# The opening of a fused attention and feed-forward kernel: weights loaded group by group instead of in quarters of all groups

## The chip, the cores and the metric

The kernel runs on all 8 cores of one Trainium2 chip. Each pair of cores works on one of four batches; each core of a pair has 16 of the 32 query heads (8 of the 16 key and value heads). The metric is the device time of the slowest core in microseconds; lower is better.

## The reference

Shapes: x is 4 x 2048 x 4096, all float32. The reference, cut to what matters:

```python
xn = _layernorm(x, axis=-1)
q = (xn @ Wq.T + bq)...   # 32 heads of 128
k = (xn @ Wk.T + bk)...   # 16 heads of 128
v = (xn @ Wv.T + bv)...   # 16 heads of 128
w = softmax(causal(q k^T / sqrt(32)))
s = w v                                        # attention
base = xn @ base_W.T
probs = softmax(xn @ router_W.T); top 2 of 8 experts, renormalised
inc = ((xn lora_A_e) * weight_e) lora_B_e, summed over experts
g = silu(base + 2 * inc)
return x + s * g
```

## The kernel before

Each core keeps its whole batch of x, transposed and in bf16, in SBUF: `xn` is 128 partitions x 4 blocks of 512 tokens x 32 chunks of 128 channels x 512. x and the weights arrive as float32 and are cast to bf16 by the transfer; sizes below are those in SBUF, so that a quarter of a block of x (8 chunks) is 1 MiB, and the weights of one group (one head's K, V, or one of two Q) are 1 MiB too. A projection tile such as `("K", 0, ts)` (head pair 0, block ts) is 32 matmuls of 128x512 into one PSUM bank, cut into four pieces k = 0..3 of 8 matmuls (`proj_piece`, L550; the matmul is L566).

The opening treats head pair 0. It cannot wait for the layer norm, so it projects the raw x and corrects afterwards: TensorE collects sums of x and of its squares per token (`statistics`, L587, L595 and L599; e = 0..7 takes four chunks each), then their means (`means`, L603, L607 and L608). ScalarE makes the squares (`squares`, L954, L959), which need two buffers. `weight_rows` (L610, L616) sums each weight group over channels; VectorE copies the result (`row_out`, L770), `weight_sums` (L631, L636) finishes them, and VectorE copies these (`sums_out`, L775). Each projection is then multiplied by the inverse deviation (L821) and shifted by mean times weight sum, a row that ScalarE writes (`shift_row`, L982) and VectorE adds (L829); this add frees the PSUM bank. Next VectorE normalises x of the block in place, in 16 operations (`normalise`, L783 and L786), 13 of them ahead of the next block's work.

The order of TensorE in the opening is written by hand. In block 0, quarter k of x and quarter k of all four groups (tensor `w0`) are used together: a piece of K, of V, of the first Q and of the second Q, with the two statistics between, and the weight rows of that quarter. In blocks 1 to 3, lists `todo` and `after` say which piece comes when and after which piece each statistics comes. `FIRST_BANKS` gives each tile its bank: block 1's K and V have new banks (the V bank also held weight rows and sums), its two Qs take those of K and V of block 0. `PREV` makes piece 0 of a tile wait until the bank is free.

After the opening come the small low-rank projections (L643), the router (L690), and then `ORDER`, a list made by a planner ahead of the run, which interleaves projections of the next heads, base pieces (L578), scores (L732), and products (L746) to the end. All loads of x and weights stand on the queue of GpSimd, in program order: x and `w0` in turn for block 0, x of blocks 1 to 3, the low-rank weights (L1058) and the router's. Then weights of the next head pair go into `wr[0]` and `wr[1]` (the first and second quarter of `ws`; `load_ring`, L1037) and base weights into the other half (`load_base`, L1044), each as soon as TensorE's count of pieces, `pj_mm`, says that what lay there has been used.

Of the kernel before, what the change touches and what calls it, by code (L numbers as in the profile page):

```python
# [124 lines left out]
NFIRST = 10  # L125

# [300 lines left out]
def build_program():  # L427
# [4 lines left out]
    w0 = nc.dram_tensor("w0", [4, 128, 4096], F32, kind="ExternalInput")  # L432
# [16 lines left out]
    with ExitStack() as stack:  # L449
# [57 lines left out]
        for n in (["const_in", "cast_in", "konst_set", "sq_done", "sq_used", "p32_v", "p32_s", "mean_mm",  # L507
                   "ln_row", "ln_act", "xn_op", "row_bf", "wsel_set", "wrow_mm", "wrow_ev", "wsum_mm", "wsum_ev",
                   "scaled", "shift_done", "lg_mm", "lg_ev", "gate_v", "gate_s", "mid_mm", "mid_done",
                   "pj_mm", "kvq_free", "s_mm", "masked", "max_done", "exp_done", "t_mm", "t_ev", "o_mm",  # L510
                   "sum_done", "rcp_done", "o_ev", "th_done", "g_done", "lb_in", "v_in"] + ["t_in%d" % n for n in range(NT)]
                  + ["xin%d" % n for n in range(16)]
                  + ["wr%d_in%d" % (r, k) for r in range(2) for k in range(4)]
                  + ["w0_in%d" % k for k in range(4)]
                  + ["wf_in0", "wf_in1", "la_in0", "la_in1"]
                  + ["x_add%d" % n for n in range(G)]
                  + ["out_st%d" % n for n in range(G)]):
            sem[n] = en(nc.semaphore(n))
# [23 lines left out]
        def tensor_program(E):  # L542
# [7 lines left out]
            def proj_piece(tile, k):  # L550

                ts, dst = tile[2], banks[BANK[tile]]
                if tile[1] == 0:
                    g = {"K": 0, "V": 1}[tile[0]] if tile[0] != "Q" else 2 + tile[3]
                    w, insem, need = ws[:, 4096 * k + 1024 * g - 1024 * k:], sem["w0_in%d" % k], 16
                else:
                    n = ring_no(tile)
                    w, insem, need = wr[n % 2], sem["wr%d_in%d" % (n % 2, k)], 16 * (n // 2)
                E.wait_ge(insem, need)
                if tile[1] == 0:  # L560
                    E.wait_ge(sem["xin%d" % (4 * ts + k)], 16)
                if k == 0:
                    wait_bank(PREV[tile])
                chunks = ring_chunks(k) if tile[1] > 0 else range(8 * k, 8 * k + 8)
                for no, ch in enumerate(chunks):
                    m = nc.tensor.matmul(dst[:, :], w[:, 128 * ch:128 * ch + 128], xn[:, ts, ch, :],  # L566
                                         start=(k == 0 and no == 0), stop=(k == 3 and no == 7))
                m.then_inc(sem["pj_mm"], 1)
# [18 lines left out]
            def statistics(ts, e):  # L587
# [5 lines left out]
                E.wait_ge(sem["xin%d" % (4 * ts + e // 2)], 16)  # L593
# [16 lines left out]
            def weight_rows(k):  # L610

                E.wait_ge(sem["w0_in%d" % k], 16)
                for m in (2 * k, 2 * k + 1):
                    for g in range(4):
                        w = ws[:, 4096 * k + 1024 * g + 512 * (m % 2):4096 * k + 1024 * g + 512 * (m % 2) + 512]
# [15 lines left out]
            def weight_sums(n):  # L631

                E.wait_ge(sem["wrow_ev"], n + 1)
# [13 lines left out]
            for k in range(4):  # L647
                proj_piece(("K", 0, 0), k)
                statistics(0, 2 * k)
                proj_piece(("V", 0, 0), k)  # L650
                statistics(0, 2 * k + 1)
                proj_piece(("Q", 0, 0, 0), k)
                if k == 3:
                    means(0)
                proj_piece(("Q", 0, 0, 1), k)
                weight_rows(k)
            E.wait_ge(sem["wsel_set"], 6)
            weight_sums(0)
            after = {1: {1: [0], 3: [1], 5: [2], 7: [3], 8: [4], 9: [5], 11: [6, 7]},
                     2: {4 + e: [e] for e in range(8)},  # L660
                     3: {4 + e: [e] for e in range(8)}}
            for ts in range(1, 4):
                kv, qq = (("K", 0, ts), ("V", 0, ts)), (("Q", 0, ts, 0), ("Q", 0, ts, 1))
                todo = [(tile, k) for pair in (kv, qq) for k in (0, 1) for tile in pair]
                todo += [(tile, k) for k in (2, 3) for tile in kv + qq]
                for no, (tile, k) in enumerate(todo):
                    if ts == 1 and no == 1:
                        E.wait_ge(sem["wsum_ev"], 1)
# [83 lines left out]
        def vector_program(E):  # L752
# [35 lines left out]
            for ts in range(4):  # L788
# [27 lines left out]
                for g, dst in enumerate([kT[0][:, block(ts)], vT[:, :], qT[0][:, block(ts)], qT[1][:, block(ts)]]):  # L816
                    n = 4 * ts + g
                    E.wait_ge(sem["pj_mm"], 16 * ts + 13 + g)
# [110 lines left out]
        def scalar_program(E):  # L929
# [24 lines left out]
            def squares(ts, e):  # L954
                n = 8 * ts + e
                E.wait_ge(sem["xin%d" % (n // 2)], 16)
# [31 lines left out]
            for ts in range(4):  # L988
                partials(ts)
                inverse_root(ts)  # L990
                if ts == 0:
                    E.wait_ge(sem["wsum_ev"], 1)
# [6 lines left out]
                if ts < 3:  # L999
                    for e in range(2 if ts > 0 else 0, 8):  # L1000
                        squares(ts + 1, e)
# [32 lines left out]
        def gpsimd_program(E):  # L1034
# [16 lines left out]
            for k in range(4):  # L1051
                load_x(0, k)
                E.dma_start(ws[:, 4096 * k:4096 * k + 4096], w0[k, :, :]).then_inc(sem["w0_in%d" % k], 16)
            for ts in range(1, 4):
                for q in range(4):
                    load_x(ts, q)
# [3 lines left out]
            E.wait_ge(sem["pj_mm"], 48 + 7)  # L1060
# [5 lines left out]
            E.wait_ge(sem["pj_mm"], ENDS[("Q", 0, 3, 1)] + 1)  # L1066
            for k in range(8):
                load_base(0, k)
# [95 lines left out]
def _host_prep(inputs):  # L1164
# [18 lines left out]
    for h in range(2):  # L1183
# [6 lines left out]
            w0=np.stack([np.concatenate([_group(groups[g])[:, 1024 * k:1024 * k + 1024] for g in (0, 8, 16, 24)], 1)  # L1190
                         for k in range(4)]).astype(np.float32),
# [28 lines left out]
```

## Time and profile before

| | us |
|---|---|
| median of 3 runs | 1735.77 |
| lowest and highest | 1734.1 and 2002.56 |
| profiled execution | 1734.36 |
| its slowest core, first to last instruction (the span) | 1732.8 |
| spans of the other cores | 1721.5 to 1730.8 |

The profile is of one execution on its slowest core, core 6. Its page gives the busy time of each engine, the chain that ended last, and the groups of instructions; further views of the trace list the waits and the instructions in order of time. Times in a timeline are microseconds from the start of the span. In this program TensorE reads both operands from SBUF, so each of its waits is for data, for a free bank or for a result of another engine. The highest of the three runs, 2002.56, was disturbed and is not compared with.

### The profile page before, as it was taken

What the parts mean: (1) busy time and instruction counts of PE and PEld (TensorE: products, weight loads), DVE (VectorE), ACT (ScalarE), POOL (GpSimd) and SP (SyncE); (2) the same over time, 40 slices, a digit from 0 to 9 for tenths busy, and PEclk for the clock granted to TensorE, in tenths of its full rate; (3) what the DMA queues carried; (4) which work ended last, traced back from release to release, by engine and by line L of the source; (5) the groups of instructions that cost most, each with busy time, mean ns of one, the idle gap of its engine ahead of it and who ended that gap; (6) DMA issues with size and microseconds to landing.
All of it is one profiled execution on the core that took longest, in us unless ns stands there. A gap on an engine that the chain in (4) does not pass through costs nothing.

```text
span 1732.8 us, 35498 instructions; the slowest of 8 cores (1721.5 to 1732.8 us)
## 1 busy us (share of the span) xinstructions
PE 1659.0 (96%) x11598; PEld 1022.8 (59%) x11784; DVE 734.2 (42%) x1671; ACT 553.7 (32%) x1072; POOL 259.6 (15%) x339
## 2 busy tenths in 40 slices
PE   4799999999999999999999999999999999999987
PEld 1333466665666566656666466665666566665666
DVE  0478744544343334333434334343434333333454
ACT  2355123333332232332232323232323223223433
POOL 2001101112111210130111211111111211112001
PEclk9999999999999999999999999999999999999999
DMA  9995526969665965696756956669655967669557
GB/s 152 173 173 68 60 44 97 117 98 133 100 87 89 132 95 86 100 123 91 111 87 88 138 90 93 95 101 121 99 85 90 135 86 106 89 87 143 87 91 120
DMA packets 443390, 180.24 MB, mean 104 GB/s; under 512 B 316368, under 2 KB 440400, under 8 KB 440656
## 3 DMA queue, kind: packets, MB, share of 16 engines
q0 software_dynamic: 115824, 85.55, 39.0%
q1 hardware_dynamic: 327392, 92.42, 32.2%
q8 instruction: 104, 1.70, 0.4%
q14 instruction: 70, 0.57, 0.1%
HBM read 154.35 MB, written 16.78 MB: 99 GB/s over the span
## 4 chain that ended last, share of the span: by engine, by line
PE 87%; DMA 7%; issue 3%; DVE 2%; ACT 1%; SPq 0%; another core or an unknown queue 0%; POOL 0%; DVEq 0%; ACTq 0%; POOLq 0%
PE pj L566 42%; PE pj L578 25%; PE Ob L746 6%; PE S L732 6%; DMA pp<-pp 4%; DMA ws<-w 2%; PE S L643 2%; PE S L566 1%; PE Ob L566 1%; DMA out<-gt 1%; PE pj L584 1%; DVE negm L897 1%; PE S L595 1%; ACT pp L1018 0%; SPq L1121 0%
## 5 line engine op out<-in xcount | busy, mean ns | idle before, releaser
L566 PE MATMUL pj<-xn,ws 128*128 128x512 bf16 x3755 | 868.5, 380 | 33.9 <-DMA ws<-w 27.8
L566 PEld LDWEIGHTS pj<-xn,ws 128*128 128x128 bf16 x3872 | 371.6, 98 | 445.7 <-issue 41.7
L1018 ACT ACTIVATE pp<-S,negm 128x1024 bf16<-128x1024 f32 (+2 forms) x378 | 323.5, 859 | 683.6 <-DVE negm L901 356.2
L578 PE MATMUL pj<-ws,xn 128*128 128x256 bf16 x4096 | 479.8, 273 | 2.5 <-DVE gt L907 2.4
L578 PEld LDWEIGHTS pj<-ws,xn 128*128 128x128 bf16 x4096 | 397.2, 98 | 67.1 <-issue 5.5
L897 DVE TENSOR_REDUCE negm<-S 128x1 f32<-128x1024 f32 (+2 forms) x378 | 342.1, 907 | 183.3 <-PE S L732 149.1
L1086 POOL DMA_DIRECT2D gt<-xsel x128 | 110.6, 864 | 838.5 <-DVE gt L925 729.4
L925 DVE SCALAR_TENSOR_TENSOR gt<-Ob,rcp,gt 128x128 f32<-128x128 f32 x256 | 89.8, 351 | 279.0 <-PE Ob L746 244.6
L746 PE MATMUL Ob<-vt,pp 128*128 128x128 bf16 x2176 | 164.6, 220 | 16.0 <-DVE gt L925 8.6
L746 PEld LDWEIGHTS Ob<-vt,pp 128*128 128x128 bf16 x2176 | 141.6, 98 | 62.5 <-issue 25.9
L907 DVE SCALAR_TENSOR_TENSOR gt<-gt,pj 128x256 f32<-128x256 f32 x128 | 53.9, 421 | 272.5 <-ACT gt L1028 272.4
L1037 POOL DMA_DIRECT2D ws<-wkqv x112 | 86.1, 770 | 554.3 <-PE pj L566 469.2
L732 PE MATMUL S<-kT,qT 128*128 128x512 bf16 (+3 forms) x569 | 147.9, 346 | 8.6 <-ACT pp L1018 5.4
L895 DVE TENSOR_TENSOR S<-S,maskn 128x128 f32<-128x128 f32 x224 | 65.9, 294 | 126.4 <-PE S L732 125.8
L1028 ACT ACTIVATE gt<-pj 128x256 f32<-128x256 f32 x128 | 48.9, 382 | 157.4 <-PE pj L584 118.6
L732 PEld LDWEIGHTS S<-kT,qT 128*128 128x128 bf16 x628 | 58.7, 98 | 49.6 <-issue 6.6
L959 ACT ACTIVATE pp<-xn 128x2048 bf16<-128x2048 bf16 x32 | 60.4, 1906 | 49.6 <-DMA xn<-xb 36.9
L1018 ACT ACTIVATION_READ_ACCUMULATOR pp<-S,negm 128x1 f32 x378 | 74.1, 196 | 0.0
L950 ACT ACTIVATE qT<-pj,bq 128x512 bf16<-128x512 f32 x56 | 38.5, 687 | 102.8 <-PE pj L566 74.6
L1044 POOL DMA_DIRECT2D ws<-wf x64 | 48.6, 767 | 64.1 <-PE pj L566 23.9
L920 DVE RECIPROCAL rcp<-rsum 128x1 f32<-128x1 f32 x256 | 40.8, 159 | 13.9 <-DVE rsum L916 0.9
L584 PE MATMUL pj<-lB,midgT 128*128 128x256 bf16 x128 | 34.9, 273 | 0.0
(115 smaller groups left out, 477.5 us busy)
## 6 DMA issues: line engine op xcount, KB each, us to landing
ws<-wkqv POOLq DMA_DIRECT2D x112, 256.0 KB, 5.0
xn<-xb POOLq DMA_DIRECT2D x16, 1024.0 KB, 75.9
ws<-wf POOLq DMA_DIRECT2D x64, 256.0 KB, 8.2
gt<-xsel POOLq DMA_DIRECT2D x128, 128.0 KB, 4.3
out<-gt SPq DMA_DIRECT2D x128, 128.0 KB, 2.1
pp<-pp SPq DMA_TRANSPOSE x384, 3.8
ws<-w POOLq DMA_DIRECT2D x4, 1024.0 KB, 34.0
kT<-wkqv POOLq DMA_DIRECT2D x1, 512.0 KB, 121.7
```

What stands on the lines that cost most here:

```text
L566: m = nc.tensor.matmul(dst[:, :], w[:, 128 * ch:128 * ch + 128], xn[:, ts, ch, :], start=(k == 0 and no == 0), stop=(k == 3 and no == 7))
L578: m = nc.tensor.matmul(dst, xn[:, tb // 4, ch, 128 * (tb % 4):128 * (tb % 4) + 128], wfs[:, 256 * ch:256 * ch + 256], start=(ch == 0), sto ...
L732: m = nc.tensor.matmul(slot[:, k - k0:e - k0], qT[j][:, 128 * qb:128 * qb + 128], kT[i % 2][:, k:e], start=True, stop=not (mask and e == k1))
L746: m = nc.tensor.matmul(Ob[:, 0:128], probs_t(n, k0, k1)[:, k - k0:k - k0 + 128], vt[i % 2][:, k:k + 128], start=(k == 0), stop=(k == 128 * ...
L895: nc.vector.tensor_add(diag, diag, maskn[:, :]).then_inc(sem["masked"], 1)
L897: nc.vector.tensor_reduce(negm[:, c + h:c + h + 1], row, AX.X, ALU.max, negate=True).then_inc(sem["max_done"], 1)
L907: nc.vector.scalar_tensor_tensor(gslot[f % G], gslot[f % G], 1.0, pj[BANK[it[1]]][:, 0:256], ALU.add, ALU.mult).then_inc(sem["g_done"], 1)
L925: nc.vector.scalar_tensor_tensor(gj, Ob[:, 0:128], rcp[:, s % NR:s % NR + 1], gj, ALU.mult, ALU.mult).then_inc(sem["o_ev"], 1)
L959: nc.scalar.activation(sqb[n % 2], xn[:, ts, 4 * e:4 * e + 4, :], AF.Square).then_inc(sem["sq_done"], 1)
L1018: nc.scalar.activation(probs(n, k0, k1), scores(n)[:, 0:k1 - k0], AF.Exp, bias=negm[:, top:top + 1], scale=1.0, accum_out=rsum[:, c + h:c ...
L1037: E.dma_start(wr[n % 2].rearrange(pairs, m=4, k=4)[:, k], wkqv[group].rearrange(pairs, m=4, k=4)[:, k]).then_inc(sem["wr%d_in%d" % (n % 2, ...
L1086: E.dma_start(gslot[f % G], xsel[i, 128 * qb:128 * qb + 128, :], accum_op=ALU.add).then_inc(sem["x_add%d" % (f % G)], 16)
```

## The change

The four groups of block 0 are loaded one after the other instead of in quarters of all. Block 0's x comes first, with K's weights in two halves in between, then V's and the two Qs' in halves. x quarters 0 and 3 of block 0 and quarter 0 of block 1 come in halves too, each with its own semaphore, so that matmuls, sums and squares can begin on half a quarter. TensorE works through block 0 tile by tile, K with all statistics, then V (the means after its second piece), then the Qs; the weight rows come at the end, and their sums after K's first piece of block 1. Block 1 goes round K, V, Q, Q quarter by quarter, with the statistics in four pairs; block 2 stays; block 3 goes tile by tile, with its statistics one piece earlier. ScalarE makes the first two squares of block 1 before it waits for the weight sums. With the groups in order in `ws`, the next weights are loaded after each group's last use in block 3.

```diff
+IN_HALVES = (0, 3, 4)
...
-                    w, insem, need = ws[:, 4096 * k + 1024 * g - 1024 * k:], sem["w0_in%d" % k], 16
+                    w, insem, need = ws[:, 4096 * g:4096 * g + 4096], sem["w0_in%d" % (2 * g + k // 2)], 16
...
                 for no, ch in enumerate(chunks):
+                    if tile[1] == 0 and no == 4 and 4 * ts + k in IN_HALVES:
+                        E.wait_ge(sem["xin_b%d" % (4 * ts + k)], 16)
...
             def weight_rows(k):
 
-                E.wait_ge(sem["w0_in%d" % k], 16)
+                for g in range(4):
+                    E.wait_ge(sem["w0_in%d" % (2 * g + k // 2)], 16)
...
             def weight_sums(n):
 
+                if n == 0:
+                    E.wait_ge(sem["wsel_set"], 6)
...
             for k in range(4):
                 proj_piece(("K", 0, 0), k)
                 statistics(0, 2 * k)
-                proj_piece(("V", 0, 0), k)
                 statistics(0, 2 * k + 1)
-                proj_piece(("Q", 0, 0, 0), k)
-                if k == 3:
-                    means(0)
-                proj_piece(("Q", 0, 0, 1), k)
-                weight_rows(k)
-            E.wait_ge(sem["wsel_set"], 6)
-            weight_sums(0)
-            after = {1: {1: [0], 3: [1], 5: [2], 7: [3], 8: [4], 9: [5], 11: [6, 7]},
+            for tile in (("V", 0, 0), ("Q", 0, 0, 0), ("Q", 0, 0, 1)):
+                for k in range(4):
+                    proj_piece(tile, k)
+                    if tile[0] == "V" and k == 1:
+                        means(0)
+                    if tile == ("Q", 0, 0, 1) and k == 1:
+                        weight_rows(0)
+                        weight_rows(1)
+            weight_rows(2)
+            weight_rows(3)
+            after = {1: {1: [0, 1], 5: [2, 3], 9: [4, 5], 12: [6, 7]},
                      2: {4 + e: [e] for e in range(8)},
-                     3: {4 + e: [e] for e in range(8)}}
+                     3: {3 + e: [e] for e in range(8)}}
             for ts in range(1, 4):
                 kv, qq = (("K", 0, ts), ("V", 0, ts)), (("Q", 0, ts, 0), ("Q", 0, ts, 1))
-                todo = [(tile, k) for pair in (kv, qq) for k in (0, 1) for tile in pair]
-                todo += [(tile, k) for k in (2, 3) for tile in kv + qq]
+                if ts == 1:
+                    todo = [(tile, k) for k in range(4) for tile in kv + qq]
+                elif ts == 2:
+                    todo = [(tile, k) for pair in (kv, qq) for k in (0, 1) for tile in pair]
+                    todo += [(tile, k) for k in (2, 3) for tile in kv + qq]
+                else:
+                    todo = [(tile, k) for tile in kv + qq for k in range(4)]
                 for no, (tile, k) in enumerate(todo):
                     if ts == 1 and no == 1:
+                        weight_sums(0)
                         E.wait_ge(sem["wsum_ev"], 1)
...
-                    E.wait_ge(sem["pj_mm"], 16 * ts + 13 + g)
+                    E.wait_ge(sem["pj_mm"], 16 * ts + (4 * g + 4 if ts in (0, 3) else 13 + g))
...
                 inverse_root(ts)
                 if ts == 0:
+                    squares(1, 0)
+                    squares(1, 1)
                     E.wait_ge(sem["wsum_ev"], 1)
...
-                    for e in range(2 if ts > 0 else 0, 8):
+                    for e in range(2, 8):
...
-            for k in range(4):
-                load_x(0, k)
-                E.dma_start(ws[:, 4096 * k:4096 * k + 4096], w0[k, :, :]).then_inc(sem["w0_in%d" % k], 16)
-            for ts in range(1, 4):
-                for q in range(4):
-                    load_x(ts, q)
+            def load_x_half(ts, q, h):
+                c0 = 8 * q + 4 * h
+                E.dma_start(xn[:, ts, c0:c0 + 4, :],
+                            xb[ts, :, c0:c0 + 4, :]).then_inc(sem["xin%s%d" % (("", "_b")[h], 4 * ts + q)], 16)
+
+            def load_first(g, h):
+                E.dma_start(ws[:, 4096 * g + 2048 * h:4096 * g + 2048 * h + 2048],
+                            wkqv[8 * g, :, 2048 * h:2048 * h + 2048]).then_inc(sem["w0_in%d" % (2 * g + h)], 16)
+
+            load_x_half(0, 0, 0)
+            load_first(0, 0)
+            load_x_half(0, 0, 1)
+            load_x(0, 1)
+            load_first(0, 1)
+            load_x(0, 2)
+            load_x_half(0, 3, 0)
+            load_x_half(0, 3, 1)
+            for g in range(1, 4):
+                for h in range(2):
+                    load_first(g, h)
+            load_x_half(1, 0, 0)
+            load_x_half(1, 0, 1)
+            for n in range(5, 16):
+                load_x(n // 4, n % 4)
...
-            E.wait_ge(sem["pj_mm"], 48 + 7)
+            E.wait_ge(sem["pj_mm"], 48 + 4)
             for k in range(4):
                 load_ring(2, 1, k)
             E.wait_ge(sem["pj_mm"], 48 + 8)
             for k in range(4):
                 load_ring(3, 9, k)
-            E.wait_ge(sem["pj_mm"], ENDS[("Q", 0, 3, 1)] + 1)
-            for k in range(8):
+            E.wait_ge(sem["pj_mm"], 48 + 12)
+            for k in range(4):
+                load_base(0, k)
+            E.wait_ge(sem["pj_mm"], 48 + 16)
+            for k in range(4, 8):
                 load_base(0, k)
```

## Rows read from the trace of the kernel before

**Rows 1.** The page: busy time by engine (1) and the chain (4).

```profile
PE 1659.0 (96%) x11598; PEld 1022.8 (59%) x11784; DVE 734.2 (42%) x1671; ACT 553.7 (32%) x1072; POOL 259.6 (15%) x339
...
PE 87%; DMA 7%; issue 3%; DVE 2%; ACT 1%; SPq 0%; another core or an unknown queue 0%; POOL 0%; DVEq 0%; ACTq 0%; POOLq 0%
```

**Rows 2.** Waits of TensorE, whole span: us in total, times, longest us.

```profile
PE pj L566 <- DMA ws<-w: 27.8, 4, 19.8
...
PE Ob L746 <- DMA pp<-pp: 7.2, 12, 1.3
```

**Rows 3.** Timeline, TensorE: start us, us, what, count [idle before <-releaser].

```profile
44.50 1.67 PE L566 MATMUL pj<-xn,ws 128*128 128x512 bf16 x7 [3.65 <-DMA ws<-w]
...
56.75 3.05 PE L566 MATMUL pj<-xn,ws 128*128 128x512 bf16 x7 [3.54 <-DMA ws<-w]
...
64.39 1.02 PE L607 MATMUL S<-gt 128*128 128x512 f32 x2
...
66.10 1.89 PE L566 MATMUL Ob<-xn,ws 128*128 128x512 bf16 x7
67.92 0.62 PE L616 MATMUL S<-ws,ones 128*32 128x512 bf16 x8
69.94 1.03 PE L636 MATMUL S<-rsum,pp 128*128 128x4 f32 x8 [1.40 <-DVE pp L770]
70.82 3.61 PE L566 MATMUL S<-xn,ws 128*128 128x512 bf16 x16
...
78.09 0.40 PE L599 MATMUL S<-pp,ones 128*32 128x512 bf16 x4 [3.32 <-ACT pp L959]
...
99.05 0.40 PE L595 MATMUL S<-xn,ones 128*32 128x512 bf16 x4
...
100.03 3.63 PE L566 MATMUL S<-xn,ws 128*128 128x512 bf16 x16
103.49 1.02 PE L607 MATMUL S<-gt 128*128 128x512 f32 x2
```

**Rows 4.** Timeline, ScalarE.

```profile
12.63 3.71 ACT L959 ACTIVATE pp<-xn 128x2048 bf16<-128x2048 bf16 x2 [10.29 <-DMA xn<-xb]
...
76.05 5.50 ACT L959 ACTIVATE pp<-xn 128x2048 bf16<-128x2048 bf16 x3
```

**Rows 5.** DMA issues: what, queue, count, KB each, median us to landing.

```profile
kT<-wkqv POOLq DMA_DIRECT2D x1, 512.0 KB, 121.7
vt<-wkqv POOLq DMA_DIRECT2D x1, 512.0 KB, 124.2
```

**Rows 6.** Timeline, GpSimd: when these two were issued.

```profile
12.18 0.70 POOL L1058 DMA_DIRECT2D kT<-wkqv  x1
12.70 0.71 POOL L1058 DMA_DIRECT2D vt<-wkqv  x1
```

**Rows 7.** Timeline, VectorE.

```profile
71.07 0.16 DVE L775 COPY negm<-S 128x4 f32<-128x4 f32 x1 [1.28 <-PE S L636]
...
72.88 0.69 DVE L829 TENSOR_TENSOR kT<-gt 128x512 bf16<-128x512 f32 x1 [0.41 <-ACT gt L982]
...
74.54 0.69 DVE L829 TENSOR_TENSOR vT<-gt,midgT 128x512 bf16<-128x512 f32 x1 [0.17 <-ACT gt L982]
...
94.14 1.22 DVE L783 TENSOR_TENSOR xn<-xn,midgT 128x2048 bf16<-128x2048 bf16 x1
```

**Rows 8.** Timeline, TensorE of core 4.

```profile
77.15 0.62 PE L599 MATMUL S<-pp,ones 128*32 128x512 bf16 x4 [3.33 <-ACT pp L959]
...
105.30 1.02 PE L607 MATMUL S<-gt 128*128 128x512 f32 x2
```

**Rows 9.** Spans and mean granted clock by core.

```profile
core 4: 1727.7 us, clock 0.993
```

**Rows 10.** Line L1037, the ring's transfers behind block 3: durations, starts, landing.

```profile
L1037 POOL DMA_DIRECT2D ws<-wkqv x8: 742/742/755, 157.3 to 162.5; - x8
...
DMA to landing us min/median/max: 5.0/11.2/14.7
```

More of the change, by code:

```diff
@@ L431, in build_program @@
     wkqv = nc.dram_tensor("wkqv", [33, 128, 4096], F32, kind="ExternalInput")
-    w0 = nc.dram_tensor("w0", [4, 128, 4096], F32, kind="ExternalInput")
     wf = nc.dram_tensor("wf", [NH, 128, 8192], F32, kind="ExternalInput")
@@ L513, in build_program @@
                   + ["wr%d_in%d" % (r, k) for r in range(2) for k in range(4)]
-                  + ["w0_in%d" % k for k in range(4)]
+                  + ["w0_in%d" % k for k in range(8)]
+                  + ["xin_b%d" % n for n in IN_HALVES]
                   + ["wf_in0", "wf_in1", "la_in0", "la_in1"]
@@ L592, in statistics @@
                     E.wait_ge(sem["ln_row"], 5 * (ts - 1) + 3)
-                E.wait_ge(sem["xin%d" % (4 * ts + e // 2)], 16)
+                E.wait_ge(sem["xin%s%d" % ("_b" if e % 2 and n // 2 in IN_HALVES else "", n // 2)], 16)
                 for c in range(4):
@@ L610, in weight_rows @@
             def weight_rows(k):
-                E.wait_ge(sem["w0_in%d" % k], 16)
+                for g in range(4):
+                    E.wait_ge(sem["w0_in%d" % (2 * g + k // 2)], 16)
                 for m in (2 * k, 2 * k + 1):
                     for g in range(4):
-                        w = ws[:, 4096 * k + 1024 * g + 512 * (m % 2):4096 * k + 1024 * g + 512 * (m % 2) + 512]
+                        w = ws[:, 4096 * g + 512 * m:4096 * g + 512 * m + 512]
                         mm = nc.tensor.matmul(banks[5][32 * g:32 * g + 32, :], ones[:, :], w, start=(m == 0), stop=(m == 7))
@@ L955, in squares @@
                 n = 8 * ts + e
-                E.wait_ge(sem["xin%d" % (n // 2)], 16)
+                E.wait_ge(sem["xin%s%d" % ("_b" if e % 2 and n // 2 in IN_HALVES else "", n // 2)], 16)
                 if n >= 2:
@@ L1189, in _host_prep @@
             wkqv=np.stack([_group(g) for g in groups] + [lAg]).astype(np.float32),
-            w0=np.stack([np.concatenate([_group(groups[g])[:, 1024 * k:1024 * k + 1024] for g in (0, 8, 16, 24)], 1)
-                         for k in range(4)]).astype(np.float32),
             wf=np.stack([_group(bW[c]) for c in cols]).astype(np.float32),
```

## The prediction, made before the changed kernel was run

> **What bounds the kernel now.** I read the page first. TensorE is busy 96% of the span, and the chain that ended last is 87% TensorE and 7% DMA [rows 1]. So a microsecond counts only if TensorE stands idle for it. Next I read the waits of TensorE over the whole span: the pieces of L566 waited four times for `ws<-w`, 27.8 us together, the longest 19.8 us from the start. The rest are many short ones in the body, such as 12 waits of L746 for a transposed tile, 7.2 us in all [rows 2]. The timeline of TensorE then shows what the change can touch: waits before pieces (3.65 us at 44.50, 3.54 at 56.75), 1.40 us for the copied weight row at 69.94, and 3.32 us at 78.09 for ScalarE's first square of block 1 [rows 3]. The reader should see why each occurs. Piece k needs quarter k of x and a transfer holding quarter k of all four weight groups, so the last fourth of the work begins when the eighth MiB has landed. The square is late because ScalarE takes it up (76.05) only after four shift rows, though its x came long before [rows 3, 4].
>
> Everything is counted to one mark, the start of the means of block 1 (L607), 103.49 us now [rows 3]. Behind it the order by blocks hardly changes and no piece waited for data, so what is won at the mark should reach the end.
>
> **Landing times.** The transfers of one queue land one after another. The first MiB (x) was there at 12.63 [rows 4], the second at 19.8 [rows 2], the eighth at 56.75 [rows 3]: (56.75 - 19.8) / 6 = 6.16 us per MiB. The new order is cut into halves. Those I price like two half-MiB transfers that stand at the end of the same queue: issued at 12.18 and 12.70, landed after 121.7 and 124.2 us, so at 133.9 and 136.9, 3.0 us apart [rows 5, 6]; half of 6.16 is 3.08. The issue takes 0.5 us each, hidden by that. So 19.8 + 6.16 x (MiB - 2) gives: x quarter 1 (2.5 MiB) 22.9, K's second half (3) 26.0, x quarter 2 (4) 32.1, the halves of quarter 3 (4.5, 5) 35.2 and 38.3, V's halves (5.5, 6) 41.4 and 44.4, Q's four halves 47.5, 50.6, 53.7 and 56.75, x quarter 0 of block 1 (8.5, 9) 59.8 and 62.9.
>
> **The K stage.** K's four pieces, at 1.73 us (two in 103.49 - 100.03 = 3.46, [rows 3]), each follow a landing and are done before the next, at half the clock too (3.5 us against 6). A square takes 5.50 / 3 = 1.83 us [rows 4]: the last starts at 38.3 and ends at 40.1, and its statistics end near 40.7. V starts at 41.4. The stage costs nothing beyond its landings.
>
> **From V on TensorE is the bound.** Its own work sets the time if every half is there: V's second half is wanted at 41.4 + 3.5 + 1.7 = 46.6 (landed 44.4), Q's at 50.1, 53.5, 57.0 and some 61.7 (landed 47.5, 50.6, 53.7, 56.75). Slack is 2.2 us at least. The sum:
> - V and both Qs: 12 pieces x 1.73 = 20.8.
> - Means of block 0: 66.10 - 64.39 = 1.7 [rows 3].
> - Four weight rows at 0.62 = 2.5 [rows 3]. Block 0 ends at 41.4 + 25.0 = 66.4, against 68.54 now.
> - K's first piece of block 1: 68.1. It now covers the copy of the weight row, so the 1.40 us wait goes.
> - Weight sums, which the next piece must now wait for instead of running on behind another: VectorE's copy started 71.07 - 69.94 = 1.13 after them and took 0.16 [rows 3, 7]; with a little for the signal 1.4 us. On to 69.5. Of these, 0.88 (70.82 - 69.94) was spent before too.
> - 13 more pieces, 22.5, and four pairs of statistics at 100.03 - 99.05 = 0.98, 3.9 [rows 3]: the mark at 95.9, 7.6 us earlier.
>
> For the 3.32 us stall to vanish, two squares must precede it. They start on 59.8 and 62.9 and end by 64.8, and ScalarE's inverse root is long done. Without the move they would come after the shift rows, 5.0 us (76.05 - 71.07) after the copy, about 74.2, while TensorE wants the first at 71.2: the stall would be some 5 us.
>
> **What lies behind the moved waits.** VectorE now stands in order at the copy of the weight row until 66.4, so the scaled K and V of block 0 leave their banks late. K was out at 73.57 and V at 75.23, that is 2.5 and 4.2 us after the copy of the sums at 71.07 [rows 7]; now 71.7 and 73.4. Block 1 goes to Q after one piece of K and V, and wants those banks at 72.2 and 73.9: free by half a microsecond each. A late copy costs what exceeds that. The thirteen normalisings ended at 95.36, 24.3 after the same copy [rows 7]; now 93.5, while the last statistics end at 94.2: the copy of the sums (0.69) fits under V's last piece with 0.7 us to spare. Bound for both covers gone: 0 to 1.5 us; I take 0, since each fits by these rows.
>
> Squares 2 and 3 of block 1 end 5.0 + 3.7 after the copy, 77.9, wanted at 79.1. Block 2 keeps its order. In block 3 the first statistics come one piece (1.7 us) sooner, behind means that are four pieces back; the bound is 0 to 1.7, and I take 0. The earlier weight loads behind block 3, ring and base, go out as their readers end, into a queue that is empty then; no piece there waited for them, so they gain nothing.
>
> **The clock.** It could fall where TensorE idles. On this core a gap of 3.65 us left it up and one of 3.54 brought it down: the seven matmuls at 56.75 took 3.05 us against 1.67 at 44.50, a loss of 1.4 us [rows 3]. Core 4 shows the upper bound: from its squares' stall at 77.15 to its mark at 105.30 it took 28.15 us, core 6 from 78.09 only 25.40: 2.75 us more at the lower level [rows 3, 8]. The K stage has four gaps of a few us, then near-steady work from 32; whether V finds 2.4 or 1.2 GHz is open. Below nothing is excluded. I take 1.0 us of 0 to 2.75.
>
> The Trainium skill (TensorE: Matmul & The Clock Gate, HAM oscillation) says that work shorter than the wait for its data falls back to the low clock with each piece. The row at 56.75 agrees, the one at 44.50 doesn't. By the rule the K stage runs at the low clock throughout, and V begins there. That is the second rival.
>
> **The sum.** 7.6 - 1.0 = 6.6 us. The span of 1732.8 becomes 1726.2. The profiled execution took 1734.36, 1.6 more than its span: 1727.8. The median shown is 1735.77, 1.4 above it, which gives 1729.2. I say 1728.5.
>
> **Rivals.**
> *The gain doesn't reach the end.* Core 4 reached its mark 1.8 us later than core 6 and ended 5.1 us earlier (1727.7 against the span of 1732.8) [rows 3, 8, 9]; so the body makes more difference between cores than the opening. Against it: waits in the body are short and relative to TensorE's own progress (7.2 us in 12) [rows 2]. It would give 1735.
> *A low clock at V.* 2.75 us instead of 1.0, and half of the 1.5 us of VectorE's covers: 1728.5 + 1.75 + 0.75 = 1731.
> *Halves move slowly.* This ends on the other side. The ring's quarter-MiB transfers, in short rows, started at 157.3 to 162.5 and landed after 5.0 to 14.7 us: seven in 177.2 - 162.3 = 14.9, 2.13 us per quarter MiB, 4.26 for a half [rows 10], 1.18 over 3.08. Seven halves come up to V's first: it lands at 49.7, Q's last two (12 halves) at 66.7 and 70.9. TensorE then ends block 0 at 66.7 + 2 x 3.46 + 4 x 0.62 = 76.1 rather than 66.4: 9.7 us lost against 6.6 won, 1728.5 + 9.7 = 1738. It decides once each half costs over some 0.9 us more, as the eleventh half, 11 times that late, has 3.3 us of slack. Against it stands the pair at 3.0 us [rows 5, 6], of the same row length as these halves.
> The Trainium skill (DMA: Bandwidth & Descriptors, Rules for kernel authors) wants at least 1 MiB per DMA. The pair above does not bear out a loss at half that size.
>
> **How the numbers follow.** Forecast (a gain of 5 to 9 us at the end) 0.62; low clock or a lost cover 0.15; gain lost in the body 0.15; slow halves 0.05; something unseen 0.03. My range is 1722 to 1735: it holds the first two, most of the third, and the forecast's own 1725 to 1731. Over 2% is 35 us, about what a measurement of this kernel can tell from no change; the waits of the opening are 27.8 + 3.3 + 1.4 = 32.5 us and most of that is the first landing. Faster by more 0.01, within 0.98, slower 0.01.
>
> **What would show each step.** V's first piece at 41 to 42; pieces waiting for `xn<-xb` instead of `ws<-w` in the K stage and for nothing from V on; no wait for ACT at the statistics of block 1, and about 0.5 us before V's first piece of that block; the mark at 96 to 97; spans of all cores about 6 us shorter. I would be wrong if halves landed further apart than 3.1 us, if Q's pieces of block 1 waited for VectorE, or if the mark moved and the end did not.

## The result and the profile after

The changed kernel took 1727.38 us (median of 6 runs, 1725.84 to 1731.24) against 1737.64 for the kernel before in the same session: a ratio of 0.9952, 95% interval 0.9933 to 0.9971. By the 2% bound that is the same time; the interval lies below 1. Forecast was 1728.5. Disturbed executions, such as the one of 2002.56 before (without it the median before is 1736.44), are left out of the ratios and of all means below. The profiled execution took 1726.75, with a span of 1725.2 against 1732.8.

The page of the changed kernel, busy time and chain, answers to [rows 1]:

```profile
PE 1670.6 (97%) x11784; PEld 1024.7 (59%) x11784; DVE 734.2 (43%) x1671; ACT 553.0 (32%) x1072; POOL 263.0 (15%) x346
...
PE 88%; DMA 7%; issue 1%; DVE 1%; ACT 1%; SPq 1%; POOL 0%; DVEq 0%; ACTq 0%; POOLq 0%
```

TensorE still bounds the kernel. Its waits over the whole span (us in total, times, longest) answer to [rows 2]:

```profile
PE pj L569 <- DMA ws<-wkqv: 14.0, 2, 13.2
PE Ob L760 <- DMA pp<-pp: 8.9, 9, 1.9
PE pj L569 <- DMA xn<-xb: 8.8, 4, 3.5
...
PE S L569 <- DVE negm L789: 0.6, 1, 0.6
PE S L602 <- ACT pp L973: 0.3, 1, 0.3
```

The pieces waited 14.0 + 8.8 = 22.8 us for data, against 27.8. The 3.3 us for block 1's first square is gone; the 0.3 us left for ScalarE is at the last square of block 0. The 1.4 us for the copy of the weight row is gone too; instead the first V piece of block 1 waits 0.6 us for the copied sums. These waits of the opening add up to 23.7 against 32.5: 8.8 us less idle, while the mark came 7.3 us earlier. In part the waits are shorter only because TensorE was busy longer: in the K stage its matmuls run at the lower clock and fill time in which it would else wait. The timeline of TensorE shows it (start us, us, what [idle before]; it answers to [rows 3]):

```profile
13.18 1.86 PE L569 MATMUL pj<-xn,ws 128*128 128x512 bf16 x4 [13.18 <-DMA ws<-wkqv]
16.39 1.87 PE L569 MATMUL pj<-xn,ws 128*128 128x512 bf16 x4 [1.35 <-DMA xn<-xb]
...
22.95 3.57 PE L569 MATMUL pj<-xn,ws 128*128 128x512 bf16 x8 [2.86 <-DMA xn<-xb]
...
31.81 3.43 PE L569 MATMUL pj<-xn,ws 128*128 128x512 bf16 x8 [3.50 <-DMA xn<-xb]
35.17 0.40 PE L598 MATMUL S<-xn,ones 128*32 128x512 bf16 x4
...
38.22 1.02 PE L569 MATMUL pj<-xn,ws 128*128 128x512 bf16 x4 [1.04 <-DMA xn<-xb]
...
41.51 3.61 PE L569 MATMUL pj<-xn,ws 128*128 128x512 bf16 x16 [0.83 <-DMA ws<-wkqv]
44.95 1.02 PE L610 MATMUL S<-gt 128*128 128x512 f32 x2
...
66.09 1.90 PE L569 MATMUL S<-xn,ws 128*128 128x512 bf16 x8
67.83 0.95 PE L642 MATMUL S<-rsum,pp 128*128 128x4 f32 x8
69.41 1.89 PE L569 MATMUL S<-xn,ws 128*128 128x512 bf16 x8 [0.63 <-DVE negm L789]
...
72.20 3.63 PE L569 MATMUL pj<-xn,ws 128*128 128x512 bf16 x16
...
96.19 1.02 PE L610 MATMUL S<-gt 128*128 128x512 f32 x2
```

Read it from the bottom. The mark is at 96.19 instead of 103.49. V began at 41.51 and from there nothing but the 0.63 us at the weight sums interrupts TensorE; the view of its waits between 70 and 230 us is empty. Each piece of K follows a landing. ScalarE's first two squares of block 1:

```profile
59.18 1.91 ACT L973 ACTIVATE pp<-xn 128x2048 bf16<-128x2048 bf16 x1 [7.89 <-DMA xn<-xb]
62.47 1.91 ACT L973 ACTIVATE pp<-xn 128x2048 bf16<-128x2048 bf16 x1 [1.38 <-DMA xn<-xb]
```

They end at 64.4, well ahead of the first statistics of block 1, at 71.2. VectorE, against [rows 7]:

```profile
68.89 0.16 DVE L789 COPY negm<-S 128x4 f32<-128x4 f32 x1 [1.92 <-PE S L642]
...
70.71 0.69 DVE L843 TENSOR_TENSOR kT<-gt 128x512 bf16<-128x512 f32 x1 [0.41 <-ACT gt L996]
...
94.71 0.69 DVE L809 COPY gt<-S 128x512 f32<-128x512 f32 x1 [1.54 <-PE S L602]
```

K's bank was free at 71.40 (70.71 + 0.69), 0.8 us before the first Q of block 1 took it at 72.20, and the copy of the sums ended at 95.40, 0.8 us before the means at 96.19. Both covers held, by little.

### The profile page after: what moved, and what is told of

It reads as the page before. It is cut to its first block, busy times and chain, and to the rows that moved or that the text cites. A ratio compares the mean times of both kernels' runs of the same rounds, so it can differ in the third digit from the quotient of the medians.

```text
span 1725.2 us, 35716 instructions; the slowest of 8 cores (1713.8 to 1725.2 us)
## 1 busy us (share of the span) xinstructions
PE 1670.6 (97%) x11784; PEld 1024.7 (59%) x11784; DVE 734.2 (43%) x1671; ACT 553.0 (32%) x1072; POOL 263.0 (15%) x346
## 4 chain that ended last, share of the span: by engine, by line
PE 88%; DMA 7%; issue 1%; DVE 1%; ACT 1%; SPq 1%; POOL 0%; DVEq 0%; ACTq 0%; POOLq 0%
PE pj L569 43%; PE pj L581 25%; PE Ob L760 6%; PE S L746 6%; DMA pp<-pp 5%; DMA ws<-wkqv 2%; PE S L569 2%; PE S L649 2%; PE Ob L569 1%; PE pj L587 1%; DVE negm L911 1%; ACT pp L1034 1%; DMA out<-gt 1%; SPq L1158 1%; PE S L598 0%
## 5 line engine op out<-in xcount | busy, mean ns | idle before, releaser
L569 PE MATMUL pj<-xn,ws 128*128 128x512 bf16 x3872 | 887.7, 381 | 22.8 <-DMA ws<-wkqv 14.0
L746 PE MATMUL S<-kT,qT 128*128 128x512 bf16 (+1 forms) x628 | 159.8, 349 | 4.5 <-ACT pp L1034 4.5
L1044 ACT ACTIVATE gt<-pj 128x256 f32<-128x256 f32 x128 | 48.8, 381 | 155.6 <-PE pj L587 119.9
L934 DVE RECIPROCAL rcp<-rsum 128x1 f32<-128x1 f32 x256 | 40.7, 159 | 13.9 <-DVE rsum L930 0.9
```

Source lines behind the costliest of these rows:

```text
L746: m = nc.tensor.matmul(slot[:, k - k0:e - k0], qT[j][:, 128 * qb:128 * qb + 128], kT[i % 2][:, k:e], start=True, stop=not (mask and e == k1))
```

## The experiments

Two numbers are compared in each: the mark (start of the means of block 1, mean over the 8 cores of the profiled execution), and the mean span of the cores, averaged over the executions of the run. The latter is worked out from the span of every core that each result lists. It is steadier than the time of the slowest core: a single core's span scatters by some 5 us between executions of one kernel (standard deviation), the mean over 8 cores by 0.8 to 2.8 us. There are 5 to 11 executions of each kernel, so the error of a mean span is 0.3 to 0.7 us (1.0 for "before, squares early"). Each group of four ran on one chip; chips differ by some us, so only kernels of a group are compared in us. Group 2 has no run of the changed kernel, so there the end can be set only against the kernel before. The kernel before has its mark at 103.4, in its one profiled execution; it has no trace in the groups. The marks too scatter with the landing of the loads: the means of block 0 of the changed kernel start at 45.0, 45.4 and 45.8 in its three traces. From there to the mark it takes 51.23 us in all three. That stretch is given below where it says more than the mark.

| kernel | group | mark | mean span (the kernel before in that group) | ratio to before, 95% interval |
|---|---|---|---|---|
| changed, again | 1 | 96.7 | 1724.4 (1732.5) | 0.9943, 0.9917 to 0.9969 |
| 12 weight rows more | 1 | 102.2 | 1729.7 | 0.9971, 0.9953 to 0.9988 |
| squares late | 1 | 105.2 | 1732.4 | 0.9978, 0.9948 to 1.0008 |
| before, squares early | 1 | 101.5 | 1728.9 | 0.9968, 0.9947 to 0.9990 |
| loads by halves of all groups | 2 | 95.7 | 1719.1 (1726.7) | 0.9937, 0.9918 to 0.9955 |
| x whole | 2 | 97.2 | 1719.9 | 0.9966, 0.9948 to 0.9984 |
| K stage filled | 2 | 96.3 | 1721.3 | 0.9966, 0.9953 to 0.9979 |
| blocks 1 and 3 as before | 2 | 96.8 | 1720.3 | 0.9963, 0.9950 to 0.9977 |
| changed, a third time | 3 | 97.0 | 1724.0 (1731.4) | 0.9943, 0.9919 to 0.9967 |
| halves of all groups, filled | 3 | 94.7 | 1724.3 | 0.9957, 0.9940 to 0.9974 |
| statistics between | 3 | 96.3 | 1725.0 | 0.9954, 0.9926 to 0.9983 |
| halves of all groups, again | 3 | 96.7 | 1723.9 | 0.9937, 0.9906 to 0.9968 |

**Does the end follow the mark?** The changed kernel again, with no edit:

> The changed kernel once more, as the yardstick for the runs beside it. Its opening came 7.2 us earlier at the mark (start of the means of block 1, mean of the cores 96.2 against 103.4), its spans only 5.6 us shorter in the mean of the cores. Theory (what is won at the mark reaches the end): ratio to before 0.9945 to 0.9965, mark at 96 on every core, mean span behind the mark within 1.5 us of the kernel before's. Rival (the body gives part of it back): ratio above 0.997 and a body behind the mark that is again 1.6 us or more longer.

Mark 96.7, mean span 1724.4 against 1732.5 and ratio 0.9943: 6.8 us at the mark, 8.2 at the end. The third pair, in group 3:

> The changed kernel beside the next three, as their yardstick. Mark at 96 to 97.5 on every core, mean span of the cores 6 to 8 us below that of the kernel before (5.6 and 8.2 us in the two pairs so far).

Mark 97.0, mean span 7.3 us shorter. Together with the first session (spans 5.6 us shorter in the mean of one profiled execution each) the gain behind the mark scatters on both sides of what the mark shows; the 1.6 us that seemed to be given back was not there again.

The traces say the same right behind the mark: from it to the means of block 2 TensorE takes 34.6 us in the mean of the cores, in the kernel before, in the changed one and in every variant.

Then the opening was lengthened by twelve weight rows whose result nobody needs:

```diff
             weight_rows(2)
-            weight_rows(3)
+            weight_rows(3, False)
+            for r in range(3):
+                for k in range(4):
+                    weight_rows(k, r == 2)
```

> The changed kernel with 12 weight rows more at the end of block 0 (their result is thrown away and made again): 12 x 0.49 = 5.9 us more of TensorE's work, nothing else. Theory (the end follows the mark one for one): mark at 102.1, time 5.9 us above the changed kernel. Rival (the body sets the end and absorbs the opening): mark at 102.1, time within 2 us of the changed kernel.

The timeline of TensorE of this kernel, the rows at the end of block 0 (weight rows 0 and 1 stand earlier):

```profile
66.42 6.29 PE L620 MATMUL S<-ws,ones 128*32 128x512 bf16 x112
72.64 1.90 PE L569 MATMUL S<-xn,ws 128*128 128x512 bf16 x8
```

112 matmuls instead of 16. The mark came 5.6 us later than the changed kernel's (102.2 - 96.7, unrounded 5.56) and the mean span grew by 1729.7 - 1724.4 = 5.4. From the means of block 0 to the mark it is 5.25 us more (56.48 against 51.23); the other 0.3 us of the mark is a later landing. Time spent in the opening reaches the end one for one within the error. The rival that the body absorbs it falls.

**What carries the gain?** The squares put back, the load order kept:

```diff
                 if ts == 0:
-                    squares(1, 0)
-                    squares(1, 1)
                     E.wait_ge(sem["wsum_ev"], 1)
...
-                    for e in range(2, 8):
+                    for e in range(2 if ts > 0 else 0, 8):
```

> The changed kernel with the first two squares of block 1 back behind ScalarE's four shift rows. Theory (they are needed ahead): TensorE waits for ScalarE at the first two statistics of block 1, about 4.3 + 1.6 us; the mark comes 5.9 us later, at 102, and with a fall of the clock up to 2.7 us later still; time 6 to 8 us above the changed kernel, so nearly all of the gain is gone. Rival (the load order alone carries the gain): time within 2 us of the changed kernel.

Timeline of TensorE of this kernel (its slowest core, 2):

```profile
76.81 0.62 PE L602 MATMUL S<-pp,ones 128*32 128x512 bf16 x4 [4.28 <-ACT pp L973]
...
78.61 0.62 PE L602 MATMUL S<-pp,ones 128*32 128x512 bf16 x4 [0.76 <-ACT pp L973]
79.16 5.78 PE L569 MATMUL pj<-xn,ws 128*128 128x512 bf16 x16
```

A wait of 4.28 us came as expected, the second was shorter (0.76), as the first matmuls after it ran slow; and the clock fell: 16 matmuls took 5.78 us, against 3.63 at 72.20 in the changed kernel. The mark came 8.5 us later (105.2), 8.2 of it behind the means of block 0 (59.40 us against 51.23), the mean span grew by 8.1, and the kernel before is no longer beaten clearly. So the load order without the early squares is worth nothing that can be measured: what it wins up to block 1 it waits away there.

The other half alone, the kernel before with the squares moved:

```diff
                 if ts == 0:
+                    squares(1, 0)
+                    squares(1, 1)
                     E.wait_ge(sem["wsum_ev"], 1)
...
-                    for e in range(2 if ts > 0 else 0, 8):
+                    for e in range(2, 8):
```

> The kernel before, with only the two squares of block 1 moved ahead of the wait for the weight sums. Theory: the stall of 1.6 to 3.3 us at its first statistics of block 1 goes, with the fall of the clock that followed it on some cores; mark at 99.5 to 100.3 on all cores; time 3 to 4 us below the kernel before. Rival (the two squares push the shift rows back by 3.7 us and TensorE then waits for the banks of block 0): mark where it was, time unchanged.

The mean span fell by 1732.5 - 1728.9 = 3.7 us (from unrounded values), as expected, with an error of 1.1. The mark came to 101.5 in the mean, not 100: the cores lie between 99.7 and 103.9. Most of that lateness stands ahead of the edit: the means of block 0 start at 65.0 here and at 63.6 in the kernel before. From them to the mark it takes 36.4 us against 39.8, 3.4 us less. On core 3, its slowest, no wait for ScalarE is left, but the clock is low at the start of block 1:

```profile
70.58 1.03 PE L636 MATMUL S<-rsum,pp 128*128 128x4 f32 x8 [1.40 <-DVE pp L770]
71.47 5.30 PE L566 MATMUL S<-xn,ws 128*128 128x512 bf16 x16
```

The 1.40 us wait is still there, and 5.30 us for 16 matmuls instead of 3.61 [rows 3]. Squares alone give 3.7 us, the rest of the change without them about nothing, both together 8.2 in the same group: the two parts need each other.

**The K stage and the clock.** Eight matmuls of no use behind each of the first three pairs of statistics:

```diff
                 statistics(0, 2 * k + 1)
+                if k < 3:
+                    for _ in range(8):
+                        nc.tensor.matmul(banks[5], ws[:, 0:128], ws[:, 0:512], start=True, stop=True)
```

> The changed kernel with 8 matmuls of no use (128x512, result thrown away) behind each of the first three pairs of statistics of the K stage, to fill the waits for x. Theory (the K stage follows its landings even at 1.2 GHz, and the clock is back before V): granted clock 2.4 GHz from about 20 us on, V still at 41.5, mark within 0.3 us of the changed kernel. Rival (the low clock in the K stage costs time): V and the mark 1 us or more earlier.

Timeline of TensorE of this kernel:

```profile
20.28 2.38 PE L659 MATMUL S<-ws 128*128 128x512 bf16 x8
22.49 1.89 PE L569 MATMUL pj<-xn,ws 128*128 128x512 bf16 x8
...
31.59 3.52 PE L569 MATMUL pj<-xn,ws 128*128 128x512 bf16 x8 [3.03 <-DMA xn<-xb]
...
41.24 3.61 PE L569 MATMUL pj<-xn,ws 128*128 128x512 bf16 x16 [0.61 <-DMA ws<-wkqv]
```

K's second piece ran in 1.89 us instead of 3.57, so the filling did raise the clock there, though it fell once more over the 3.03 us wait before the third (3.52). The expectation of a high clock throughout missed. What it was meant to test held: the start of V's stage did not move (the means of block 0 at 45.06 in the mean of the cores, 44.99 in the changed kernel), and the mark is 96.3, with 51.23 us between the two in both kernels. The low clock in the K stage costs nothing there.

**Whole quarters of x.**

```diff
-IN_HALVES = (0, 3, 4)
+IN_HALVES = ()
...
-            load_x_half(0, 0, 0)
+            load_x(0, 0)
             load_first(0, 0)
-            load_x_half(0, 0, 1)
...
-            load_x_half(0, 3, 0)
-            load_x_half(0, 3, 1)
+            load_x(0, 3)
...
-            load_x_half(1, 0, 0)
-            load_x_half(1, 0, 1)
+            load_x(1, 0)
```

> The changed kernel with quarters 0 and 3 of x in block 0 and quarter 0 in block 1 loaded whole instead of in halves. Theory: the last quarter lands at the same 38.2, but both its squares then follow: the last statistics end at 42.3 and V begins there instead of at 41.5; mark 0.8 us later, time within 1.5 us of the changed kernel. Rival (small transfers are slow, whole ones land sooner): V starts at 41.5 or earlier and the mark is not later.

On the profile's core the quarter landed at 37.8, its two squares ran to 41.5 (both are in the first row), and TensorE waited for the second:

```profile
37.80 3.71 ACT L973 ACTIVATE pp<-xn 128x2048 bf16<-128x2048 bf16 x2 [2.07 <-DMA xn<-xb]
...
41.65 0.40 PE L602 MATMUL S<-pp,ones 128*32 128x512 bf16 x4 [1.18 <-ACT pp L973]
42.10 3.61 PE L569 MATMUL pj<-xn,ws 128*128 128x512 bf16 x16
```

V at 42.10, mark 97.2, 0.2 to 1.0 us later than the marks of the changed kernel (96.2, 96.7 and 97.0). From the means of block 0 to the mark it is 51.23 us as in the changed kernel, so whatever halves give lies ahead of V. They are not slower and help by no more than a microsecond.

**Blocks 1 and 3.** The orders of the kernel before in both, with the three waits of the loads set to the last readers (13, 14 and 15 instead of 4, 8 and 12):

```diff
-            after = {1: {1: [0, 1], 5: [2, 3], 9: [4, 5], 12: [6, 7]},
+            after = {1: {1: [0], 3: [1], 5: [2], 7: [3], 8: [4], 9: [5], 11: [6, 7]},
...
-                     3: {3 + e: [e] for e in range(8)}}
+                     3: {4 + e: [e] for e in range(8)}}
```

> The changed kernel with the orders of blocks 1 and 3 as in the kernel before (statistics of block 1 one by one, block 3 by halves of pairs), the loads behind block 3 waiting for the last readers. Theory (these parts are worth next to nothing): statistics one by one take 0.65 us each where a pair takes 0.98, so the mark comes 0.5 to 0.8 us later; block 3 the same; time within 1.5 us of the changed kernel. Rival (the new order of block 1 is what avoids waits for x or for banks): TensorE waits in block 1, mark over 1.5 us later.

Mark 96.8, and TensorE waits between 60 and 230 us for nothing but the same 0.6 us at the weight sums. From the means of block 0 to the mark it takes 51.89 us instead of 51.23: the new order of block 1 is worth 0.66 us, within the 0.5 to 0.8 that were expected. What block 3's is worth at the end the spans don't tell, as the group has no changed kernel; there is no wait there that it removes.

**Can the opening be shorter?** Loads: x quarters 0 and 1 with the first halves of all four groups, x quarters 2 and 3, then the second halves:

```diff
             load_x(0, 1)
-            load_first(0, 1)
+            for g in range(1, 4):
+                load_first(g, 0)
             load_x(0, 2)
             load_x_half(0, 3, 0)
             load_x_half(0, 3, 1)
-            for g in range(1, 4):
-                for h in range(2):
-                    load_first(g, h)
+            for g in range(4):
+                load_first(g, 1)
...
                     if ts == 1 and no == 1:
                         weight_sums(0)
+                        statistics(1, 0)
+                        statistics(1, 1)
                         E.wait_ge(sem["wsum_ev"], 1)
```

The rest of the edit, not shown, brings TensorE's order in line: pieces 0 and 1 of all tiles, then statistics 4 to 7, then pieces 2 and 3 of all.

> The changed kernel with its loads re-ordered: quarters 0 and 1 of x with the first halves of all four groups, then quarters 2 and 3, then the second halves; TensorE works in that order, and the first two statistics of block 1 stand between the weight sums and the wait for them. By the landing times (6.16 us per MiB) 8 pieces can be done by 36 us instead of 2, and from K's second half at 47.5 TensorE is the bound: 47.5 + 8 x 1.73 + 1.7 + 1.0 = 64.0 for the end of block 0 against 66.1, and 0.6 less at the sums. Theory (landings and TensorE's own work set the mark): mark at 93.5, 2.7 us ahead of the changed kernel, time 2 to 3 us below it. Rival (banks of block 0 come free too late for block 1's Q, as VectorE starts with the sums): mark no more than 1.5 us ahead, with TensorE waiting for VectorE at piece 0 of both Qs.

The mark was 95.7, not 93.5. Timeline of TensorE of its core 4, and below it the granted clock there in two stretches (stretch, its length, PE busy and its instructions, clock, DMA share, GB/s):

```profile
41.93 0.40 PE L602 MATMUL S<-pp,ones 128*32 128x512 bf16 x4 [1.18 <-ACT pp L980]
...
48.02 5.15 PE L569 MATMUL pj<-xn,ws 128*128 128x512 bf16 x15 [1.02 <-DMA ws<-wkqv]
```

```profile
42.00:44.00 2.00, 0.82 (x12) 1.00 1.06 172
...
46.00:48.00 2.00, 0.62 (x4) 0.50 1.06 174
```

K's second half came at 48.0, half a microsecond behind what was worked out (47.5). But the last four statistics each wait for a square (0.9 to 1.7 us on this core), the clock falls to half, and it is still low where TensorE becomes the bound: 15 matmuls in 5.15 us. From 50 to 230 us TensorE waits for no other engine on any core, so the rival of the banks falls. This is the case that the K stage of the changed kernel escapes. The same once more in group 3, beside its yardsticks:

> The kernel with the re-ordered loads once more, on the chip of the changed kernel and of the filled one. Theory (its clock falls before K's second pieces in most executions): mark 0.3 to 1.2 us ahead of the changed kernel in the mean of the cores and 1.2 to 2 us behind the filled kernel; mean span likewise between the two.

Mark 96.7, 0.3 us ahead of the changed kernel. And with the gaps filled:

```diff
             for e in range(4, 8):
+                for _ in range(5):
+                    nc.tensor.matmul(banks[4], ws[:, 0:128], ws[:, 0:512], start=True, stop=True)
                 statistics(0, e)
```

> The kernel with the re-ordered loads (halves of all groups) and five matmuls of no use ahead of each of the last four statistics of block 0, 20 in all. In the run without them TensorE stood idle 1.2 to 1.7 us at each of these statistics, the granted clock fell to 0.50 from about 45 to 51 us and the first pieces behind 47.5 took 5.15 to 6.11 us for 16 matmuls instead of 3.6. Theory (the fall of the clock is what kept the mark at 95.7 instead of 93.5): clock stays 1.00 from 36 us on, means of block 0 at 51.2, mark at 93.6 to 94.4 on all cores, mean span 2 to 3 us below the changed kernel. Rival (the mark is late for another reason, a landing or a bank): mark stays at 95.7.

Timeline of TensorE of this kernel, core 3:

```profile
49.48 3.61 PE L569 MATMUL pj<-xn,ws 128*128 128x512 bf16 x16 [0.63 <-DMA ws<-wkqv]
```

and the granted clock of the same core in the stretch before it:

```profile
46.00:48.00 2.00, 2.00 (x17) 1.00 1.05 178
```

The 16 matmuls take 3.61 us again, the means of block 0 start at 52.2 instead of 54.1 in the mean of the cores, and the mark is at 94.7 against 96.7. 0.2 of these 1.9 us are an earlier landing (K's second half began at 48.8 instead of 49.0 in the mean of the cores), so the fall of the clock cost 1.7 us. But the end did not follow: 1724.3 against 1724.0 for the changed kernel and 1723.9 for the unfilled one, where 2.3 and 1.9 us less were due. With an error of 0.7 to 0.9 us for a difference that is more than chance is likely to do. The traces show no loss: from the mark to the means of block 3 all three take 69.8 us, and in the profiled executions the filled kernel's mean span is 2.0 us below the changed kernel's (1723.2 and 1725.2), about what the marks say. The shortfall is in the mean over the executions. What took it back wasn't found; it stays open. No version beats the changed kernel by more than the measurement can tell.

**The wait for the weight sums.** Only the last part of the diff above (the first two statistics of block 1 between the sums and the wait):

> The changed kernel with only the first two statistics of block 1 moved between the weight sums and the wait for them. Theory: the 0.62 us for which TensorE waited for VectorE's copy at V's first piece of block 1 is filled; mark 0.5 to 0.6 us earlier than the changed kernel, time the same within what can be measured. Rival (the banks of block 0 then come free too late for the Qs of block 1, which are wanted 0.6 us sooner after the sums): a wait for VectorE shows at the first piece of a Q, and the mark stays.

Timeline of TensorE of this kernel:

```profile
67.82 0.95 PE L642 MATMUL S<-rsum,pp 128*128 128x4 f32 x8
68.70 0.40 PE L598 MATMUL S<-xn,ones 128*32 128x512 bf16 x4
...
69.68 1.90 PE L569 MATMUL S<-xn,ws 128*128 128x512 bf16 x8
71.53 3.61 PE L569 MATMUL pj<-xn,ws 128*128 128x512 bf16 x16
```

The wait is gone: Q of block 1 starts 1.85 us after V (69.68) with no wait for its bank. The means of block 0, which the edit can't touch, and the mark lie 50.55 us apart (96.25 - 45.70) against 51.23 in the changed kernel beside it (96.99 - 45.76): 0.7 us won. At the end it can't be measured (1725.0 and 1724.0, with an error of 0.7).

## Why the prediction came out as it did

*Landing times* held. V's first half was there at 41.5 (said: 41.4), the halves of block 1's first quarter of x by 59.2 and 62.5 (59.8, 62.9). The pair of half-MiB transfers at the end of the old queue was the right price for halves; the rival of slow halves is excluded by V's start on all eight cores, 40.8 to 42.1. Eight halves landed between 38.22 and 62.47, 3.03 us each, beside 3.08 for half a MiB in the old order; the first of them, from x's last half to V's first, took 3.3. The working of that rival has a slip: with 3.3 us of slack at the eleventh half, halves begin to cost time at 0.3 us each above the price, not at 0.9; at 0.9 the whole gain would be gone. The Trainium skill (DMA: Bandwidth & Descriptors, Rules for kernel authors) asks for at least 1 MiB per DMA for the most bandwidth. No loss at half a MiB shows here. But these sizes are those in SBUF; as float32 at the source the same half is 1 MiB, so the pair is below the rule's bound, as the prediction has it, only if the size at the destination is meant.

*The K stage costs nothing beyond its landings*: held, even at the lower clock, and the filled kernel shows it.

*The sum from V on* held step by step: block 0 ended at 66.1 (66.4), the wait at the weight sums was 0.63 us (about 0.5), the mark came at 96.2.

*The clock* is the term that was mis-sized: I took 1.0 us of 0 to 2.75 between V and the mark, and the measured cost there is 0. The sum without it gave 95.9, the mark was at 96.19, so the opening won 7.3 us and not 6.6. What I hadn't worked out is that the clock comes back within the K stage. TensorE works through the third piece (3.43 us) at the lower level without a gap, and the statistics right behind it run at the higher (0.40 us at 35.17), as do the last four matmuls of K in 1.02 us at 38.22 and V's in 3.61 for 16. The granted clock of these stretches (stretch, its length, PE busy and its instructions, clock, DMA share, GB/s):

```profile
32.00:34.00 2.00, 2.00 (x6) 0.50 1.09 182
34.00:36.00 2.00, 2.00 (x20) 0.76 0.98 160
36.00:38.00 2.00, 1.18 (x8) 1.00 0.99 160
```

By the rule of the Trainium skill (TensorE: Matmul & The Clock Gate, HAM oscillation) work shorter than its wait for data falls back to the low clock with each piece. The second and third pieces of K did run at the lower level, 3.57 and 3.43 us; but at that level the second piece and its statistics (22.95 to 28.3) took 5.4 us, longer than the 3.50 us of the next wait. That V would begin at the lower clock, as I drew from the rule, did not come, on any core. Nor were the two rows that the prediction set beside it cases of the rule: ahead of both waits, 3.65 us at 44.50 and 3.54 at 56.75, TensorE had worked for some 8.7 us. In the kernel with halves of all groups the clock was low where TensorE became the bound, for 1.7 us at the mark. So that a wait can bring the clock down was right; where it does was wrong for this kernel, as it depended on what ran just before TensorE became the bound.

*The moved waits* held: both of VectorE's covers stood, with 0.8 us each where 0.5 and 0.7 were worked out. Without the early squares I expected a stall of some 5 us; the kernel that leaves them late waited 4.28 + 0.76 and lost 8.5 us at the mark, since the clock fell too. That the load order depends on them so far is more than I had said.

*The end follows the mark*: held, by the padded kernel (5.6 and 5.4 us) and by three pairs; the filled kernel with halves of all groups is the exception. The rival that the body takes the gain falls. What spoke for it, core 4 ending ahead of core 6 in spite of a later mark, was scatter: over 73 executions of the kernel before in the three groups, core 4 ended anywhere from 19 us ahead of core 6 to 14 us behind it, 1.0 us ahead in the mean. For the same reason the sign "spans of all cores about 6 us shorter" missed: in the first pair of traces one core was 13.9 us shorter and another 0.5 us longer, with 5.6 in the mean.

*The number* owes something to luck. The worked sum gives 1729.2; nothing in the prediction accounts for the step to 1728.5. The slowest core's span came out 7.6 us shorter, as the sum has it without the clock's 1.0, but one core's span scatters by some 5 us, and the medians are 9.1 us apart (1736.44 and 1727.38) where the marks moved by 7.2. What bears the prediction out is the steps up to the mark, not the last microsecond.

## What to carry to other kernels

When a reordering of loads brings an engine to a point sooner, look for what it needs there from others and move that too: here each half alone gave 0 and 3.7 us, both together 8.2. Count the opening to a mark that all variants share, read the mark in the trace, and check once with a padded kernel that the end follows it; the slowest core's time alone would not have told 5 us from 8. Gaps right before a stretch that TensorE bounds weigh more than others: here they cost 1.7 us at the mark, since the stretch started at half the clock, while the lower clock in the K stage, bound by transfers, was free.

## What the runs showed of the hardware that was not expected

The clock column doesn't tell everything. Between 22 and 26 us the changed kernel's profile shows a granted clock of 1.00, and yet K's second piece, 8 matmuls, took 3.57 us, as long as at the lower level; after eight extra matmuls the same piece took 1.89. Ahead of the first change in that column, here between 30 and 32 us, the durations told the level and the column did not.

No long gap was needed for the clock to fall. In the kernel with halves of all groups three waits of 0.9 to 1.2 us (core 4), with the eight matmuls of a statistics between one and the next, stood ahead of the fall to 0.50; with five more matmuls ahead of each of these statistics the granted clock stayed at 1.00. In the filled K stage a single wait of 3.03 us stood ahead of the fall.
